# Turning the first entry's tokens beside the plan, and moving the second entry's statistics beside the first head's V and scores

## The chip, the cores and the metric

The kernel runs on one core of a Trainium2 chip. Its engines are TensorE (PE in the profile, its weight loads PEld), VectorE (DVE), ScalarE (ACT), GpSimd (POOL) and SyncE (SP), which issues all loads and stores here. The metric is the device time of one execution in microseconds; less is better.

## The reference

Two entries (B = 2) of 512 tokens of width 1024 attend, with 32 heads of 128, to a context of 1024 rows each. Then a gated memory layer follows. The part that the change touches is the start of the attention:

```python
x = x + tanh(g_xattn) * attention(_layernorm(x), ctx, mask, bias, Wq, Wk, Wv, Wo)
q = (hidden_q @ Wq).reshape(b, lq, h, dh)      # hidden_q: normalised tokens
k = (hidden_kv @ Wk).reshape(b, lk, h, dh)     # hidden_kv: context
v = (hidden_kv @ Wv).reshape(b, lk, h, dh)
score = einsum('bqhd,bkhd->bhqk', q, k) * scale + position_bias
probs = softmax(where(mask, score, -inf))
```

The mask admits only a stretch of keys at the end of each entry's context, which is found at run time.

## The kernel before

**The plan.** The mask of both entries is loaded whole (`mask_all`), VectorE reduces it (`seen`), TensorE sums the result over the partitions, and 16 small operations of VectorE work out where the admitted keys lie (`make_plan`, L1785 to L1808). All engines then branch on the mode. With these inputs all take the mode TIGHT (`attend_tight`): a window of 160 keys per entry, so a context of 320 columns for both entries. The other two modes are in the program and don't run.

**Precision.** Every fp32 operand is split in a high part, which ScalarE copies out as fp32r, and a low part, which VectorE subtracts (`less`, L1029). A product then has three matmuls for each of the 8 chunks of the width, 24 for one projection of one head.

**The start of TIGHT.** A transposed group is half a tile of 128 tokens: four transposes of 128 columns into one bank by TensorE (L1835), a copy by ScalarE (L2662), a subtraction by VectorE (L1029). There are 22: 8 for the tokens of entry 0 (k = 0 to 7), 6 for the context (8 to 13, of which 10 and 11 have 64 rows), 8 for the tokens of entry 1 (14 to 21). All use four banks in turn, and group k waits for the split of group k - 4. In VectorE's program stand, in this order: statistics of entry 0 (`tile_stats`, two `bn_stats` and one aggregate for each of four tiles), split of head 0's k weights, `make_rstd`, the normalising of tiles (`normal`, L1056) with the splits of the groups 0 to 7 between, the splits 8 to 13, the splits of q and v, the split of K, statistics of entry 1 and its `make_rstd`, the split of entry 0's queries, normalising and splitting of entry 1. The normalised tile goes to a place for two tiles (`xn_stage`). TensorE's program has the groups 0 to 13, K and entry 0's queries of head 0, the groups 14 to 21, entry 1's queries, then the heads.

**A head** (`head`, all three engines): TensorE does eight score tiles (L1840; two banks in turn, so tile t waits until VectorE has taken tile t - 2), after each 3 of the 24 matmuls of V (L1849); K of the next head (`fill(0)`); four transposed blocks (`turn_v`, `turn_p`); the next head's queries of entry 0 (`fill(1)`, L2198); the products with V; the next head's queries of entry 1. The score is added to the bias by VectorE (L1394), and ScalarE takes the exponential (L2938). In head 0 the k weights of head 1 are copied and split after the first or second tile. GpSimd adds the masked positions to the bias, for which VectorE makes `hide_n`.

**SyncE's queue.** Gate, mask, k of head 0, x of entry 0 in four tiles; after the plan the context, y (x of entry 1), q and v of head 0, the mask's windows, k of head 1; after the 14th split the bias of head 0, q and v of head 1. The context's addresses come from the plan.

## Time and profile before

| | us |
|---|---|
| median of 3 runs | 1297.95 |
| lowest, highest | 1295.99, 1298.06 |
| profiled execution, its own time | 1298.19 |
| its span | 1296.40 |
| plan's last operation ends | 14.02 |
| entry 1's first group starts | 50.95 |
| entry 1's queries of head 0 start | 60.58 |
| K of head 1 starts (timeline) | 77.57 |
| queries of head 1 start | 82.76 |

The profile is of one execution. Times of the rows are microseconds from the start of the span. PEclk is the clock granted to TensorE as a share of 2.4 GHz. The span up to 82.76 is the start and most of head 0; from there to about 836 come heads 1 to 31, then the output projection and the memory layer.

### The profile page before, as it was taken

What the parts mean: (1) busy time and instruction counts of PE and PEld (TensorE: products, weight loads), DVE (VectorE), ACT (ScalarE), POOL (GpSimd) and SP (SyncE); (2) the same over time, 40 slices, a digit from 0 to 9 for tenths busy, and PEclk for the clock granted to TensorE, in tenths of its full rate; (3) what the DMA queues carried; (4) which work ended last, traced back from release to release, by engine and by line L of the source; (5) the groups of instructions that cost most, each with busy time, mean ns of one, the idle gap of its engine ahead of it and who ended that gap; (6) DMA issues with size and microseconds to landing.
All of it is one profiled execution on the core that took longest, in us unless ns stands there. A gap on an engine that the chain in (4) does not pass through costs nothing.

```text
span 1296.4 us, 19557 instructions
## 1 busy us (share of the span) xinstructions
PE 1234.6 (95%) x6719; PEld 1080.1 (83%) x6719; DVE 768.6 (59%) x1617; ACT 587.3 (45%) x1220; POOL 192.1 (15%) x283
## 2 busy tenths in 40 slices
PE   2799999999999999999999999899999999999986
PEld 2689889899899899899899899778888787788864
DVE  6666666766666666666666666532222573564466
ACT  2355555555555555555555555431111243353533
POOL 0112112112112112112112112000000041002022
PEclk9799999999999999999999999899999999999988
DMA  8244354354354454454464454765555566566623
GB/s 264 62 120 137 105 170 133 108 171 128 113 171 124 118 169 122 118 171 118 119 174 115 121 173 122 222 234 193 190 193 193 193 254 224 195 242 219 229 73 132
DMA packets 195760, 208.45 MB, mean 161 GB/s; under 512 B 14595, under 2 KB 146693, under 8 KB 195525
## 3 DMA queue, kind: packets, MB, share of 16 engines
q1 hardware_dynamic: 195652, 207.12, 51.0%
q8 instruction: 55, 0.90, 0.3%
q14 instruction: 53, 0.43, 0.1%
HBM read 169.33 MB, written 37.75 MB: 160 GB/s over the span
## 4 chain that ended last, share of the span: by engine, by line
PE 92%; DVE 4%; ACT 1%; DMA 1%; issue 1%; DVEq 0%; SPq 0%; ACTq 0%
PE proj_ps L2198 27%; PE turn_ps L2339 10%; PE score_ps L2339 9%; PE turn_ps L1849 9%; PE proj_ps L1849 9%; PE score_ps L1840 6%; PE proj_ps L2339 3%; PE turn_ps L1835 3%; PE score_ps L1835 3%; PE proj_ps L2381 2%; PE head_ps L2258 2%; PE out_ps L2258 2%; PE out_ps L2339 2%; PE head_ps L2339 2%; PE proj_ps L2317 1%; PE head_ps L2371 1%
## 5 line engine op out<-in xcount | busy, mean ns | idle before, releaser
L1029 DVE TENSOR_TENSOR wo_n<-wo_in,wo_n 128x1024 fp32r<-128x1024 f32 x96 | 127.0, 1324 | 219.2 <-ACT wo_n L2662 219.0
L943 POOL TENSOR_TENSOR bias_n<-bias_n,hide_n 128x160 f32<-128x160 f32 x256 | 141.4, 576 | 664.2 <-DMA bias_n<-in_fside_Bx32xSxS_dram 611.8
L2662 ACT ACTIVATE wo_n<-wo_in 128x1024 fp32r<-128x1024 f32 x96 | 101.7, 1059 | 255.5 <-PE out_ps L2339 139.6
L2198 PE MATMUL proj_ps<-xnT_p,wq 128*128 128x512 f32 x768 | 182.7, 394 | 1.4 <-DVE xnT_p L1029 1.4
L2198 PE MATMUL proj_ps<-xnT_p,wq_odd 128*128 128x512 f32 x768 | 181.3, 391 | 0.0
L2198 PEld LDWEIGHTS proj_ps<-xnT_p,wq 128*128 128x128 f32 x768 | 144.0, 189 | 31.5 <-DVE xnT_p L1029 1.8
L2198 PEld LDWEIGHTS proj_ps<-xnT_p,wq_odd 128*128 128x128 f32 x768 | 143.0, 188 | 29.3
L1849 PE MATMUL turn_ps<-ctxT_n,wv 128*128 128x320 f32 x768 | 164.7, 323 | 0.0
L1394 DVE CUSTOM_DVE_ANT_0 probs_n<-score_ps,bias_n 128x160 f32<-128x160 f32 x256 | 79.9, 321 | 125.5 <-PE score_ps L1840 66.2
L2938 ACT ACTIVATE probs_n<-probs_n,row 128x160 f32<-128x160 f32 x256 | 109.4, 428 | 95.1 <-DVE row L1394 94.9
L2339 PE MATMUL turn_ps<-wo_n,oT_in 128*128 128x512 f32 x576 | 148.9, 394 | 0.0
L2339 PE MATMUL score_ps<-wo_n,oT_in 128*128 128x512 f32 x576 | 146.3, 390 | 0.0
L2339 PEld LDWEIGHTS score_ps<-wo_n,oT_in 128*128 128x128 f32 x576 | 108.1, 188 | 22.9
L2662 ACT ACTIVATE qT_p<-proj_ps 128x512 fp32r<-128x512 f32 x64 | 38.2, 597 | 196.1 <-PE proj_ps L2198 196.1
L2339 PEld LDWEIGHTS turn_ps<-wo_n,oT_in 128*128 128x128 f32 x576 | 106.3, 188 | 22.6 <-issue 1.3
L1849 PE MATMUL proj_ps<-ctxT_n,wk 128*128 128x320 f32 x768 | 119.3, 312 | 1.4 <-DVE ctxT_n L1029 1.4
L1840 PE MATMUL score_ps<-kT_n,qT_p 128*128 128x160 f32 x768 | 118.7, 264 | 2.0 <-DVE row L1394 2.0
L1840 PEld LDWEIGHTS score_ps<-kT_n,qT_p 128*128 128x128 f32 x768 | 116.4, 190 | 4.8 <-issue 2.3
L1849 PEld LDWEIGHTS proj_ps<-ctxT_n,wk 128*128 128x128 f32 x768 | 115.3, 190 | 1.7 <-DVE ctxT_n L1029 1.7
L1849 PEld LDWEIGHTS turn_ps<-ctxT_n,wv 128*128 128x128 f32 x768 | 115.8, 192 | 0.0
L964 POOL TENSOR_SCALAR hs_n<-hs_n,scal 128x1024 f32<-128x1024 f32 x8 | 23.2, 2903 | 415.5 <-PE proj_ps L2317 415.5
L1030 DVE SCALAR_TENSOR_TENSOR qT_p<-proj_ps,qT_p 128x512 fp32r<-128x512 f32 x64 | 44.1, 689 | 50.6 <-ACT qT_p L2662 50.2
(237 smaller groups left out, 1630.1 us busy)
## 6 DMA issues: line engine op xcount, KB each, us to landing
wo_in<-in_L_xattn_Wo_dram SPq DMA_DIRECT2D x96, 512.0 KB, 4.3
oT_dram<-oT_n SPq DMA_DIRECT2D x64, 512.0 KB, 3.9
bias_n<-in_fside_Bx32xSxS_dram SPq DMA_DIRECT2D x256, 80.0 KB, 2.2
raw<-in_L_xattn_Wk_dram SPq DMA_DIRECT2D x32, 512.0 KB, 5.0
raw<-in_L_xattn_Wq_dram SPq DMA_DIRECT2D x32, 512.0 KB, 5.5
raw_v<-in_L_xattn_Wv_dram SPq DMA_DIRECT2D x32, 512.0 KB, 4.1
oT_in<-oT_dram SPq DMA_DIRECT2D x32, 512.0 KB, 4.0
oT_in<-oT_dram SPq DMA_DIRECT2D x64, 256.0 KB, 2.7
```

Of the source, the lines that this page charges most:

```text
L943: nc.gpsimd.tensor_tensor(bias_n[:, n, :], bias_n[:, n, :], hide_n[:, n, :], ALU.add).then_inc(bias_masked, 1)
L1029: return V.tensor_tensor(dst, src, hi.bitcast(F32), ALU.subtract)
L1030: return V.scalar_tensor_tensor(out=dst, in0=src, scalar=scale, in1=hi.bitcast(F32), op0=ALU.mult, op1=ALU.subtract)
L1394: V.tensor_tensor_reduce(probs_tile(t), score_half[t % 2][:, 0:KW], bias_n[:, t, :], -1.0, NO_SCORE, ALU.add, ALU.min, negmax_p[:, t:t + 1 ...
L1835: last = pe.transpose(dst[:, n * P:n * P + rows], blk, ident[0:rows, 0:rows])
L1840: mm = pe.matmul(dst, a, b, start=(n == 0), stop=(n == len(pairs) - 1))
L1849: return pe.matmul(dst[:, 0:cols.stop - cols.start], w[m][:, a, c * DH:(c + 1) * DH], src[:, b, c, cols], start=(n == 0), stop=(n == 3 * N ...
L2198: return pe.matmul(dst[:, 0:cols.stop - cols.start], weights[:, a, c * DH:(c + 1) * DH], src[:, b, c, cols], start=(n == 0), stop=(n == 3 ...
L2258: mm = pe.matmul(PV_BANKS[n // 2][:, :], v_n[:, a, 3 * (n // 2), :], pT_n[:, n, h, :], start=(n == 0 and (a, h) == PASSES[0]), stop=(n == ...
L2339: mm = pe.matmul(ACC_ALL[j][:, :], oT_in[:, k % 4, t // 2, a, t % 2 * P:(t % 2 + 1) * P], wo[k % 3][:, b, n * BANK:(n + 1) * BANK], start= ...
L2662: return A.activation(dst, src, ACT.Copy, scale=scale)
L2938: A.activation(probs_tile(t), probs_tile(t), ACT.Exp, bias=negmax_p[:, t:t + 1], scale=-1.0, accum_out=rowsum_p[:, t:t + 1]).then_inc(exp_ ...
```

## The change

What it does in the mode that runs:

- SyncE loads x of entry 0 first, then the mask, q and k of head 0, and y, all ahead of the plan. After the plan come context, mask windows, v, bias (without its wait for the 14th split), k, q, v of head 1. The context is staged in other places (`stage_n`).
- The statistics of entry 0 and its `make_rstd` stand ahead of `make_plan` on VectorE. One operation more makes minus mean times reciprocal deviation.
- ScalarE normalises entry 0 (Identity with a bias and a scale per partition) in place of VectorE. TensorE turns groups 0 and 1, sums the mask, turns groups 2 to 7. The splits of the groups 0 to 7 and of q and k stand on VectorE behind the plan and ahead of the branch.
- After the branch TensorE turns groups 8 to 11, does half of entry 0's queries, groups 12 and 13, the other half, K, V of head 0, two scores, then the groups 14 to 21 in one run in banks of their own, half of entry 1's queries, two scores, the other half. Head 0 then has score tiles 4 to 7 only, with no V between.
- VectorE has statistics of entry 1's four tiles around the splits of queries and K. Tiles 0 and 1 of entry 1 are normalised by ScalarE, 2 and 3 by VectorE, all in place.
- In head 0 the k weights of head 1 come after tile 4.

The core of the diff (the two other modes, which change likewise, are left out):

```diff
-    mask_all = at("mask_all", PT, [P, B, QT, SK], U8)
+    mask_all = at("mask_all", (KQ_K[0] + 4 * KB, 8 * KB), [P, B, QT, SK], U8)
+    stage_n = [at("stage_n", part(C, 24, 8), [P, 2, D]), stage_p[1]]
+        START_NEXT = [proj_ps[1][:], turn_ps[1][:], head_ps[:], out_ps[:]]
...
             scalar_in(G_X, g_xattn, g_in)
+            load_x(0)
             sp.dma_start(mask_all[:, :, :, :], mask.rearrange("b (t p) k -> p b t k", p=P)).then_inc(mask_all_load, DMA)
+            load_weight("q", 0)
             load_weight("k", 0)
-            load_x(0)
+            load_y(1)
             sp.wait_ge(plan_step, PLANNED)
...
-                load_y(1)
-                load_weight_n("q", 0)
-                load_weight_n("v", 0)
                 for b in range(B):
                     sp.dma_start(mask_n[:, b * QT:(b + 1) * QT, :], mask_t[b][:, :, bass.ds(window_key[b], KW)]).then_inc(mask_load, DMA)
-                load_weight_n("k", 1)
-                when(start_lo, 14)
+                load_weight_n("v", 0)
                 for t in range(T):
                     load_bias(0, t)
+                load_weight_n("k", 1)
...
+                if shift:
+                    did(V.scalar_tensor_tensor(out=s(V1), in0=moments[:, half * QT:half * QT + QT, 0], scalar=-1.0, in1=s(RSTD),
+                                               op0=ALU.mult, op1=ALU.mult), wait=False)
...
+            for t in range(QT):
+                x_stats(0, t)
+            make_rstd(norm, 0, std_done, 1, True)
             make_plan()
+            for k in range(LEAD):
+                lead_group(k)
+            weight("q", 0)
+            weight("k", 0)
...
                 for k in range(8, 14):
-                    start_group(k)
-                weight_n("q", 0)
+                    lead_group(k)
                 weight_n("v", 0)
-                kq(0, 0)
                 dve.wait_ge(y_load, DMA)
-                for t in range(QT):
-                    tile_stats(norm, y, t, 1)
-                make_rstd(norm, 1, std_done, 2)
-                kq(0, 1)
-                normal(QT)
-                normal(QT + 1)
+                tile_stats(norm, y, 0, 1)
+                tile_stats(norm, y, 1, 1)
+                kq(0, 1, 0)
+                tile_stats(norm, y, 2, 1)
+                kq(0, 0, 1)
+                tile_stats(norm, y, 3, 1)
+                make_rstd(norm, 1, std_done, 2, True)
+                for t in (2, 3):
+                    normalise(y[:, t, :], y[:, t, :], 1, t).then_inc(xn_again, 1)
+                for k in range(14, 22):
+                    lead_group(k)
                 dve.wait_ge(mask_load, DMA * B)
                 V.tensor_scalar(hide_n[:, :, :], mask_n[:, :, :], 0.0, MASKED, ALU.is_equal, ALU.mult).then_inc(hide_done, 1)
+                for t in range(QT):
+                    score(0, t)
+                kq(0, 2)
                 run_tight(head)
...
-                for k in range(14):
-                    start_group(k)
+                for k in range(8, 12):
+                    lead_group(k)
+                pe.wait_ge(start_lo, 8)
+                for n in range(3 * NC, 9 * NC // 2):
+                    kq(0, n, (None, None, None))
+                lead_group(12)
+                lead_group(13)
+                for n in range(9 * NC // 2, 6 * NC):
+                    kq(0, n, (None, None, None))
                 pe.wait_ge(start_lo, 14)
-                for n in range(6 * NC):
+                for n in range(3 * NC):
                     kq(0, n, (None, None, None))
+                v_mms(0, range(3 * NC))
+                scores(0, 0, True)
+                scores(0, 1, True)
                 for k in range(14, 22):
-                    start_group(k)
+                    lead_group(k)
                 pe.wait_ge(start_lo, 22)
-                for n in range(6 * NC, 9 * NC):
-                    kq(0, n, (None, None, (kq_lo, 1)))
+                for n in range(6 * NC, 15 * NC // 2):
+                    kq(0, n, (None, None, (kq_lo, 2)))
+                scores(0, 2, True)
+                scores(0, 3, True)
+                for n in range(15 * NC // 2, 9 * NC):
+                    kq(0, n, (None, None, (kq_lo, 2)))
                 run_tight(head)
...
             pe.wait_ge(dve_step, INIT_STEPS)
+            pe.wait_ge(ident_done, 2)
+            lead_group(0)
+            lead_group(1)
             pe.wait_ge(seen_done, B)
             pe.matmul(out_ps[:, 0:B * NG], ones[:, :], seen[:, :, :].rearrange("p b n -> p (b n)"), start=True, stop=True).then_inc(seen_ps, 1)
-            pe.wait_ge(ident_done, 2)
+            for k in range(2, LEAD):
+                lead_group(k)
             pe.wait_ge(plan_step, PLANNED)
...
+            def normal(t):
+                act.wait_ge(norm_step, (t // QT + 1) * (STATS_STEPS + RSTD_STEPS))
+                if 2 <= t < QT:
+                    act.wait_ge(start_ps, 2 * (t - 1))
+                A.activation(xn_stage[:, t % 2, :] if t < QT else y[:, t - QT, :], (y0, y)[t // QT][:, t % QT, :], ACT.Identity,
+                             bias=token[:, V1, t:t + 1], scale=token[:, RSTD, t:t + 1]).then_inc(xn_done, 1)
...
+            std_of(0, STATS_STEPS)
+            normal(0)
+            normal(1)
+            for t in range(QT):
+                lead_group(2 * t)
+                lead_group(2 * t + 1)
+                if t < 2:
+                    normal(t + 2)
+            weight("q", 0, (kq_ps, 0))
+            weight("k", 0, (kq_ps, 0))
             act.wait_ge(plan_step, PLANNED)
...
-                weight_n("q", 0)
+                for k in range(8, 14):
+                    lead_group(k)
                 weight_n("v", 0)
-                kq(0, 0)
-                std_of(1)
-                kq(0, 1)
+                kq(0, 1, 0)
+                kq(0, 0, 1)
+                std_of(1, 2 * STATS_STEPS + RSTD_STEPS)
+                normal(QT)
+                normal(QT + 1)
                 for k in range(14, 22):
-                    start_group(k)
+                    lead_group(k)
+                for t in range(QT):
+                    exp(0, t)
                 run_tight(head)
```

## Rows read from the trace of the kernel before

**Rows 1.** The page, part 1: busy time, share of the span, instructions.
```profile
PE 1234.6 (95%) x6719; PEld 1080.1 (83%) x6719; DVE 768.6 (59%) x1617; ACT 587.3 (45%) x1220; POOL 192.1 (15%) x283
```
**Rows 2.** Windows: stretch, length, busy of each engine, PEclk, DMA share, GB/s.
```profile
82.76:106.95 24.19, 24.19 (x148) 21.99 (x146) 15.95 (x40) 13.04 (x33) 3.99 (x8) 1.00 0.54 157
```
**Rows 3.** The chain in order of time: start us, us, what.
```profile
1.19 6.09 DMA mask_all<-in_mask_BxSxS_bk_dram
...
7.39 2.36 DVE seen L1788 x2
...
57.24 1.93 PE score_ps L1835 x8
...
59.83 0.70 DVE xnT_p L1029
...
60.58 7.14 PE proj_ps L2198 x24
...
77.74 3.52 PE proj_ps L1849 x24
```
**Rows 4.** Timeline, plan to branch: start, us, engine, operation, idle before.
```profile
10.58 0.22 DVE L1791 TENSOR_SCALAR found<-out_ps 128x64 f32<-128x64 f32 x1 [0.84 <-PE out_ps L2632]
...
13.86 0.16 DVE L1808 TENSOR_TENSOR plan<-found 128x1 int32<-128x1 f32 x1
...
15.05 1.29 DVE L1040 BATCH_NORM_STATS2 stats<-probs 128x6 f32<-128x512 f32 x2 [1.02 <-issue]
...
16.25 1.96 SPq L762 DMA_DIRECT2D stage_p<-in_ctx_dram  x4
```
**Rows 5.** DMA issues of single stretches: KB, us from issue to landing.
```profile
mask_all<-in_mask_BxSxS_bk_dram SPq DMA_DIRECT2D x1, 1024.0 KB, 6.1
...
stage_p<-in_ctx_dram SPq DMA_DIRECT2D x1, 512.0 KB, 5.1
```
**Rows 6.** Windows of the first loads, columns as in rows 2.
```profile
3.00:4.00 1.00, 0.00 (x0) 0.00 (x0) 0.00 (x0) 0.20 (x1) 0.00 (x0) 1.00 0.94 258
8.00:9.00 1.00, 0.00 (x0) 0.00 (x0) 1.00 (x2) 0.00 (x0) 0.00 (x0) 1.00 1.05 407
```
**Rows 7.** Timeline: warm transposes, entry 1's statistics and root, its first groups.
```profile
30.11 1.06 PE L1835 MATMUL turn_ps<-ident,xn_stage 128*128 128x128 f32 x8 [0.24 <-DVE xn_stage L1056]
...
42.26 1.27 DVE L1040 BATCH_NORM_STATS2 stats<-y 128x6 f32<-128x512 f32 x2
...
47.74 0.21 DVE L1041 BATCH_NORM_AGGREGATE moments<-stats 128x2 f32<-128x12 f32 x1
...
49.19 0.16 DVE L1052 TENSOR_TENSOR token<-token 128x4 f32<-128x4 f32 x1
...
50.95 1.94 PE L1835 MATMUL turn_ps<-ident,xn_stage 128*128 128x128 f32 x8 [4.14 <-DVE xn_stage L1056]
```
**Rows 8.** ScalarE by group (busy, mean ns, idle before), then its timeline.
```profile
L2662 ACT ACTIVATE wk<-raw 128x1024 fp32r<-128x1024 f32 x32 | 33.7, 1053 | 11.3 <-DVE plan L1808 11.3
L2662 ACT ACTIVATE qT_p<-proj_ps 128x512 fp32r<-128x512 f32 x64 | 38.2, 597 | 196.1 <-PE proj_ps L2198 196.1
L2662 ACT ACTIVATE hs_n<-turn_ps,token 128x512 f32<-128x512 f32 x6 | 3.9, 681 | 2.4 <-DVE token L1599 1.8 <-PE turn_ps L2439 0.4
...
68.36 1.28 ACT L2938 ACT_TABLE_LOAD   x1
...
69.65 0.43 ACT L2938 ACTIVATE probs_n<-probs_n,row 128x160 f32<-128x160 f32 x1
```
**Rows 9.** Timeline of head 0: queries' low half, k weights' low half.
```profile
68.44 0.69 DVE L1030 SCALAR_TENSOR_TENSOR qT_p<-proj_ps,qT_p 128x512 fp32r<-128x512 f32 x1
...
71.15 1.29 DVE L1029 TENSOR_TENSOR wk<-raw,wk 128x1024 fp32r<-128x1024 f32 x1 [1.79 <-ACT wk L2662]
```
**Rows 10.** Windows, columns as in rows 2: where TensorE's clock changes.
```profile
36.00:37.00 1.00, 0.98 (x4) 0.98 (x5) 0.78 (x1) 1.00 (x2) 0.00 (x0) 0.65 0.00 0
39.00:40.00 1.00, 1.00 (x6) 1.00 (x5) 0.00 (x0) 0.00 (x0) 0.00 (x0) 0.64 0.30 69
63.00:64.00 1.00, 1.00 (x5) 0.81 (x4) 0.00 (x0) 0.00 (x0) 0.00 (x0) 0.70 0.00 0
```

## Prediction: what the change does to the time

> **What bounds the kernel now.** I read the page first. TensorE is busy 95% of the span [rows 1], so only its idle or half-clock stretches can be won. The windows then show where these are: a head in the steady state, from the first query projection of head 1 at 82.76 us, holds TensorE busy for all of its 24.19 us at full clock [rows 2]. What precedes 82.76 is therefore the only place that the edit can touch, and a microsecond won there should arrive at the end undiminished. The chain in order of time tells what sets 82.76 [rows 3]: the mask's load, the plan, the first entry's tokens, the context, VectorE's statistics of the second entry, that entry's eight turned groups (the last two end at 59.16), their last split, the query projection at 60.58, then head 0's scores with V between them, head 1's K projection, four transposes. TensorE idles 4.14 us before 50.95 [rows 7] because VectorE is late with the statistics, not because there is no work for it: V and the first scores of head 0 stand further down its program. In the last view, the clock by stretch, TensorE falls to 0.5, thus 1.2 GHz, after idle stretches: it falls within 36 to 37 after 1.4 us without work and rises within 39 to 40; it rises again within 63 to 64 [rows 10], and the groups of 50.95 to 59.16 run cold throughout.
>
> **Step 1: x ahead of the mask.** x now takes the mask's place at 1.19. Its 2.1 MB, at 258 GB/s in the first full microsecond and some 407 later [rows 6], are in at about 8.7. The first tile may be there 5.1 after its issue, as a context tile was [rows 5], so at 6.3. Four tiles of statistics take 47.95 - 42.26 = 5.7, 1.42 each [rows 7]. They end at 10.2 if only the last tile's landing counts, at 12.0 if the first one's does. I take 11.3, nearer the second since the landings of one call run together. Root and reciprocal cost 49.35 - 47.95 = 1.4 [rows 7], the added multiply one such small step, 0.2: 12.9.
>
> **Step 2: the plan is later.** TensorE has to turn groups 0 and 1 before it may sum the mask. ScalarE now normalises. No row has Identity with two operands; a copy of 128x1024 takes 1.05 and a tensor scale adds 0.08 on 512 columns [rows 8], so 1.05 to 1.3, taken 1.15. Thus 14.1, plus 1.95 for two cold groups (1.93 for eight transposes [rows 3]): 16.05. The mask lands near 12.4 (1 MB more behind x) and VectorE's two reductions (2.36 [rows 3]), done by 15.3, are hidden under this. Sum to first plan operation 0.84, plan 14.02 - 10.58 = 3.44 [rows 4]: the plan stands at 20.3, not 14.02, 6.3 later. Everything that needs its addresses moves by that.
>
> **Step 3: tokens, weights, context.** Groups 0 to 3 can be turned meanwhile, but no bank is free until VectorE splits, after the plan. Groups 4 to 7 run at TensorE 0.97, ScalarE 0.60, VectorE 0.69, so the eighth split ends at 26.25. q and k split on VectorE to 29.1 (1.05 on ScalarE, up to 1.29 on VectorE [rows 8, 9], q's beginning when ScalarE has its high half at 26.6); entering the branch costs 1.02 [rows 4]: 30.15. SyncE issues the context 16.25 - 14.02 = 2.2 after the plan [rows 4], and it lands 5.1 later [rows 5]: 27.65. Of what SyncE now issues ahead of the plan, x, mask, q, k and y, 6.3 MB at the rates of [rows 6] are through by about 20, so they don't stand before the context; were the plan on time at 14, they would, and y's 2.1 MB would cost the context some 5 us. Behind the context SyncE has the mask windows, v, the bias (no longer held until the 14th split) and k, q, v of head 1: some 9 us of issuing, so v is there about 31 and the bias about 34, and their first users come at 36 and 58. That cover is wide; both edits cost nothing. TensorE turns groups 8 to 11 by 30.65 and does half of entry 0's queries. If the clock rises at about 33 this ends at 34.5. Groups 12 and 13 (0.53 each when warm [rows 7]) are behind it: 35.55; their splits end at 36.9. VectorE is what counts now: v split 38.5, two tiles 41.35, q split 42.05, tile 43.5, k split 44.0, tile 45.4, root 47.0; ScalarE's normalising 48.2. TensorE has the other half of queries, K (3.52), V (3.5) and two scores done by 46.4, so V is hidden, and idles 1.9. Group 14 starts at 48.25, where 50.95 was: 2.7 won.
>
> **Step 4: eight groups in one run.** 8 x 0.97 = 7.8, then 1.42 to the query projection (59.16 to 60.58 [rows 3]): 57.4, so 3.2 won. Banks of their own and two tiles normalised in place remove the wait between the fourth and the fifth group. VectorE makes the hide factors after them and GpSimd masks the bias behind that, 0.5 us a tile; both lie under the query projection of 7 us. Without that cover the first score would wait some 1.5. That stretch takes 7.14 [rows 3] plus two scores, 1.2 half cold: head 0's queries end at 65.75 (before 67.72).
>
> **Step 5: the first head loses its cover.** V no longer lies between its scores. The query's hi and lo halves delay score 4 by 1.5 (the queries end at 60.58 + 7.14 = 67.72 [rows 3], their low half at 69.13 [rows 9]); before, two scores and two pieces of V lay there. Score 5 must wait on VectorE behind the split of head 1's k, itself behind ScalarE's exponential and copy (0.62 and 1.05, then 1.29 [rows 9]): score 4 is taken at 2.7 after the queries' end, the exponential ends at 3.4, the copy at 4.5, the split at 5.8, score 5 is taken at 6.1. Its bank frees score 7, done at 6.8. So K of head 1 starts 6.8 after, where it was 9.85 (67.72 to 77.57). With some 4 us idle I expect half clock there: 5.3 as in the first K (half clock from 36 to 39.7 [rows 10]), not 3.5. The transposes take 1.7, so head 1's queries start 13.8 after: 79.55. Before it was 82.76 - 67.72 = 15.04.
>
> **Sum.** Start of the groups -2.7, their run -0.5, two scores into the query stretch +1.2, head 0's rest -1.2: **-3.2 us**, span 1293.2. The profiled execution was 1298.19 for a span of 1296.40, 1.8 about it, and lies 0.24 above the median 1297.95. The forecast against the median is 1294.8.
>
> The Trainium skill, ScalarE: Activation LUTs, section Table sets, says that identity and copy stand in every table set. The section What ACT_TABLE_LOAD costs puts a switch at 2.66 us with its drain. Here the load takes 1.28 and the exponential starts 1.29 after it [rows 8]: no drain shows, the measurement decides. By the page a switch costs 2.7.
>
> **Rivals.** *A, better:* x's tiles are used as they land (statistics end 10.2, -1.1) and the clock stays up: the groups then pace with VectorE's 0.69 (-1.9), the queries after them win 1.7. With the forecast's -3.2 that is -7.9: 1290.0. Against: after 1.4 idle at 35 the clock fell [rows 10]. Chance 0.17. *B, all eaten:* every term is late, statistics 12.0 (+0.7), the clock at 0.5 through all of entry 0's first half (+1.3) and through all of K (+1.1): -0.1, or 1297.8, and up to -1.5 where one of the three fails to come. In favour: each link passes through VectorE, which has no slack. Chance 0.26. *C, table:* Identity is not in the root's set, so one load is paid before group 0 and one before group 14, 1.28 each [rows 8]: -0.6, 1297.3. By the page named above it would not happen. Chance 0.04. *D, slower:* the mask, now behind 2.1 MB and with q, k and y (3.1 MB) behind it, is served together with these and not in turn. It can be late up to 13.7; each microsecond more moves plan, context and groups. From 16.9 on nothing is won, and after all 6.3 MB at 20.3 it is +3.4: 1301.3. Against: the mask landed 6.1 after issue with k and x behind it [rows 5]. Chance 0.07. *E, not what it says:* the groups' splits come after the plan, so "while the plan is made" holds for four of eight; that is in the forecast.
>
> The Trainium skill, DMA: Bandwidth & Descriptors, section Queues, rings and completion order, says descriptors of one ring are consumed in order while completions are not first in, first out. By that D would be rare.
>
> **Numbers.** Forecast (won 1.5 to 5) 0.46, A 0.17, B 0.26, C 0.04, D 0.07. A measurement of this kernel can tell about 0.2%, 2.6 us. Faster by more: A and 0.7 of the forecast's, 0.49. Within: 0.43. Slower: 0.08. The range takes in A and half of D, 1289.8 to 1299.5.
>
> **What would show it.** In the changed profile: last statistics of x between 10.2 and 12.0; plan's last operation near 20.3; first context transpose after 27; TensorE idle about 2 us before the first group of y near 48; the queries after it near 57.4; head 1's first query matmul near 79.6 with half clock in its K. If TensorE does not wait before y's groups, VectorE was not the bound and step 3 is wrong. A plan behind 22 or a mask behind 13.7 points to D; table loads inside normalising to C. If heads from 1 on don't take 24.19, the claim that the start alone counts fails.

## The result and the profile after

| | before | after |
|---|---|---|
| median, us | 1298.01 (4 runs, 1295.99 to 1298.16) | 1289.11 (4 runs, 1287.93 to 1290.57) |
| profiled execution, its span | 1298.19, 1296.40 | 1290.57, 1288.8 |
| entry 1's first group | 50.95 | 47.81 |
| entry 1's queries of head 0 | 60.58 | 54.25 |
| K of head 1 (timeline) | 77.57 | 66.99 |
| queries of head 1 (timeline) | 82.76 | 73.86 |

The ratio of the times is 0.9935, 95% interval 0.992 to 0.995: faster by 8.9 us (0.7%), where 3.2 were forecast. The time lies 0.7 under the low end of the range. Up to the queries of head 1 the gain is 82.76 - 73.86 = 8.90, as much as the medians differ by. The two profiled executions differ by less, 7.6; why is told at the end of this section.

By part 1 of the page TensorE's matmuls are the same in number, 6719, and take 1230.1 us, 4.5 less than in [rows 1].

The timeline of the kernel after, plan and first normalising (start, us, engine, line, operation, idle before and its releaser), to compare with [rows 4]:

```profile
10.85 0.21 DVE L1048 BATCH_NORM_AGGREGATE moments<-stats 128x2 f32<-128x12 f32 x1
...
12.58 2.34 DVE L1766 TENSOR_REDUCE seen<-mask_all 128x32 f32<-128x1024 int32 x2
...
19.66 0.16 DVE L1786 TENSOR_TENSOR plan<-found 128x1 int32<-128x1 f32 x1
```
```profile
12.70 2.37 ACT L2678 ACTIVATE xn_stage<-probs,token 128x1024 f32<-128x1024 f32 x2 [1.30 <-DVE token L1061]
...
46.43 2.37 ACT L2678 ACTIVATE y<-y,token 128x1024 f32<-128x1024 f32 x2 [1.30 <-DVE token L1061]
...
53.16 1.28 ACT L2953 ACT_TABLE_LOAD   x1
```

The plan ends at 19.82. Between x's last statistics and the mask's reduction VectorE waits for no load, so the mask isn't late. TensorE's timeline, to compare with [rows 3, 7]:

```profile
14.08 1.94 PE L1820 MATMUL score_ps<-ident,xn_stage 128*128 128x128 f32 x8 [14.08 <-ACT xn_stage L2678]
...
27.00 1.94 PE L1820 MATMUL score_ps<-ident,stage_n 128*128 128x128 f32 x8 [2.72 <-DMA stage_n<-in_ctx_dram]
...
47.81 0.63 PE L1820 MATMUL proj_ps<-ident,y 128*128 128x128 f32 x4 [2.13 <-ACT y L2678]
...
51.86 0.66 PE L1820 MATMUL out_ps<-ident,y 128*128 128x128 f32 x4
54.25 3.03 PE L2200 MATMUL proj_ps<-xnT_p,wq 128*128 128x512 f32 x12 [1.73 <-DVE xnT_p L1036]
57.12 0.79 PE L1825 MATMUL score_ps<-kT_n,qT_p 128*128 128x160 f32 x6
57.74 2.93 PE L2200 MATMUL proj_ps<-xnT_p,wq 128*128 128x512 f32 x12
62.09 0.90 PE L1825 MATMUL score_ps<-kT_n,qT_p 128*128 128x160 f32 x6 [1.41 <-DVE qT_p L1037]
63.26 0.56 PE L1825 MATMUL score_ps<-kT_n,qT_p 128*128 128x160 f32 x3 [0.27 <-DVE row L1396]
66.26 0.93 PE L1825 MATMUL score_ps<-kT_n,qT_p 128*128 128x160 f32 x3 [2.44 <-DVE row L1396]
66.99 5.37 PE L1834 MATMUL proj_ps<-ctxT_n,wk 128*128 128x320 f32 x24
...
73.86 5.73 PE L2200 MATMUL proj_ps<-xnT_p,wq_odd 128*128 128x512 f32 x24
```

A group of y takes about 0.6 us here, not 0.97. The windows of the same stretch (columns as in [rows 2]) show the clock granted in full from before the groups through both halves of the queries, and at half only from about 64, after the waits of 1.41, 0.27 and 2.44:

```profile
49.00:50.00 1.00, 1.00 (x8) 0.77 (x8) 0.69 (x2) 1.00 (x3) 0.00 (x0) 1.00 0.00 0
...
60.00:61.00 1.00, 0.68 (x3) 0.21 (x2) 0.00 (x0) 0.29 (x1) 0.49 (x1) 1.00 0.43 82
...
66.00:67.00 1.00, 0.74 (x4) 0.74 (x4) 0.93 (x6) 0.52 (x2) 0.31 (x1) 0.50 0.00 0
```

From head 1 on the heads run as before, 8.9 earlier, and a projection in the memory layer starts at 1249.97, where it was 1259.51 (9.5 earlier; the 0.6 more was not followed). Yet the two profiled spans differ by only 7.6 us. A place behind it takes back 1.9 of the 9.5: two small operations of VectorE, 128 x 2 elements, that last 2.3 us. They end with GpSimd additions that started 0.07 and 0.02 before them. In the kernel before one operation was caught so (1278.12, 2.30 us, GpSimd's at 1278.05).

```profile
1268.31 2.36 POOL L976 TENSOR_TENSOR xs<-xs,hs_n 128x1024 f32<-128x1024 f32 x1 [6.99 <-ACT hs_n L2668]
1272.49 2.34 POOL L976 TENSOR_TENSOR xs<-xs,hs_n 128x1024 f32<-128x1024 f32 x1 [1.82 <-ACT hs_n L2668]
```
```profile
1268.38 2.32 DVE L1578 TENSOR_SCALAR token<-token 128x2 f32<-128x2 f32 x1
1272.51 2.35 DVE L1590 TENSOR_SCALAR token<-token,scal 128x2 f32<-128x2 f32 x1
```

### The profile page after: what moved, and what is told of

The parts are those of the page before. It is cut to its first block, busy times and chain, and to the rows that moved or that the text cites. A ratio compares the mean times of both kernels' runs of the same rounds, so it can differ in the third digit from the quotient of the medians.

```text
span 1288.8 us, 19560 instructions
## 1 busy us (share of the span) xinstructions
PE 1230.1 (95%) x6719; PEld 1075.9 (83%) x6719; DVE 764.0 (59%) x1613; ACT 593.6 (46%) x1226; POOL 191.6 (15%) x283
## 4 chain that ended last, share of the span: by engine, by line
PE 92%; DVE 4%; DMA 1%; ACT 1%; issue 1%; SPq 0%; DVEq 0%
PE proj_ps L2200 27%; PE turn_ps L2341 10%; PE score_ps L2341 10%; PE turn_ps L1834 9%; PE proj_ps L1834 9%; PE score_ps L1825 6%; PE proj_ps L2341 3%; PE score_ps L1820 3%; PE turn_ps L1820 2%; PE proj_ps L2383 2%; PE head_ps L2245 2%; PE out_ps L2245 2%; PE out_ps L2341 2%; PE head_ps L2341 2%; PE proj_ps L2319 1%; PE head_ps L2373 1%
```

## The experiments

Below, "queries" is the start of head 1's queries in TensorE's timeline (before 82.76, after 73.86). Two of the expectations give it by the chain, which puts it at 74.11 in the kernel after. Times are medians, the ratios go against the kernel before on the same chip.

**1. Is it TensorE's idleness before the groups?** My first theory was that the 4.14 us of idleness before 50.95 had cost the clock, and that V, in that gap, kept it up. To the kernel before:

```diff
+                for n in range(16):
+                    pe.matmul(out_ps[:, :], wq_n[0][:, 0, 0:DH], xnT_p[:, 0, 0, 0:S], start=True, stop=True)
```

> The kernel before, with 16 matmuls of 512 columns whose result nobody reads, put where TensorE waits for the second entry's statistics (46.8 to 50.95 us). Theory (the clock is what my forecast got wrong): TensorE stays at full clock, the eight groups run at VectorE's pace, about 7.5 instead of 9.6 us up to the query projection, and that projection takes 5.5 instead of 7.1 us. Head 1's queries then start 3 to 4 us before 82.76, the time is about 1294.5. Rival (the changed kernel gained by its own banks and by normalising in place, not by the clock): no change, 1298, with the projection at 7 us.

Measured: 1297.77 (10 runs), ratio 1.0002 (0.9992 to 1.0012), queries 81.74, so 1.0 earlier in the trace and nothing in the time. TensorE's timeline of that kernel:

```profile
46.24 3.79 PE L2290 MATMUL out_ps<-xnT_p,wq 128*128 128x512 f32 x16
50.56 1.06 PE L1835 MATMUL turn_ps<-ident,xn_stage 128*128 128x128 f32 x8 [0.53 <-DVE xn_stage L1056]
...
54.03 1.06 PE L1835 MATMUL turn_ps<-ident,xn_stage 128*128 128x128 f32 x8 [1.54 <-DVE xn_stage L1056]
56.27 1.94 PE L1835 MATMUL score_ps<-ident,xn_stage 128*128 128x128 f32 x8 [1.17 <-DVE xn_stage L1056]
59.62 2.93 PE L2198 MATMUL proj_ps<-xnT_p,wq 128*128 128x512 f32 x6 [1.41 <-DVE xnT_p L1029]
```

The first six groups ran warm (granted clock 1.00), and it gave little: TensorE waits for VectorE's next tile, 1.54 and 1.17, and by 56 to 57 the clock is at 0.50, so the queries start cold and take 7.12. The theory that a warm start is enough falls. In this execution the warm start was lost again in the run with gaps; the next kernel has the same gaps and didn't lose it.

**2. V ahead and own banks, without the new order of VectorE.** The kernel before with V of head 0 ahead of y's groups (24 matmuls, none in head 0) and the four other banks for these groups:

```diff
-                        v_mms(g, range(3 * t, 3 * t + 3))
+                        if not first:
+                            v_mms(g, range(3 * t, 3 * t + 3))
...
+                v_mms(0, range(3 * NC))
```

> The kernel before, with one part of the change alone: V of head 0 (24 matmuls, 3.5 us) ahead of the second entry's groups, no V between head 0's scores, and the groups in banks of their own. Theory: V does what filler does, so the groups and the queries gain 3 to 4 us, and V is gone from head 0, of whose 5 us some 2 come back as idle time and half clock: 1291 to 1293. Rival (V has no effect on the clock): only what V left behind in head 0 counts, 1296.

Measured: 1293.9 (7 runs, 1292.8 to 1301.42), ratio 0.9985 (0.9963 to 1.0007), unclear by its time; by the profile the queries start at 80.39, 2.4 earlier.

```profile
55.69 0.63 PE L1841 MATMUL proj_ps<-ident,xn_stage 128*128 128x128 f32 x4 [1.54 <-DVE xn_stage L1062]
...
57.92 0.63 PE L1841 MATMUL head_ps<-ident,xn_stage 128*128 128x128 f32 x4 [1.17 <-DVE xn_stage L1062]
...
60.56 5.75 PE L2204 MATMUL proj_ps<-xnT_p,wq 128*128 128x512 f32 x24 [1.57 <-DVE xnT_p L1035]
```

The gaps in the run are those of the first experiment, 1.54 and 1.17, and in both TensorE is busy up to some 0.6 us before the run. Yet here the granted clock stays at 1.00 up to 69, and the queries of entry 1 take 5.75, not 7.12. So gaps of this length did not settle by themselves whether the clock fell, and these runs don't show what else did. The eight groups take 52.21 to 60.56 = 8.35, of which the gaps are 2.7. The rest of head 0 is 80.39 - 66.31 = 14.08 instead of 15.04: half of what the change wins there comes with V's absence.

**3. V back into head 0.** The kernel after, with six of V's matmuls behind each of the scores 4 to 7 and none ahead of the groups:

```diff
+                        if first:
+                            v_mms(g, range(6 * (t - QT), 6 * (t - QT) + 6))
...
-                v_mms(0, range(3 * NC))
```

> The changed kernel with V of head 0 back between head 0's scores (tiles 4 to 7, six matmuls after each). TensorE then idles nearly 6 us before the second entry's groups instead of 2. Theory: the clock falls there, the run of groups up to the queries takes 9 instead of 6.4 us, the queries with their two scores 8 instead of 6.4; in head 0 V fills idle time, which gives back 1 to 2: 1292 to 1293.5. Rival (groups run at 0.6 us each because of their banks whatever the clock): 1289 to 1290, as the changed kernel.

Measured: 1288.7 (4 runs), ratio 0.9931 (0.9914 to 0.9947), queries 74.15, so the expected loss of 3 to 4 us did not come. TensorE now idles 3.50 before the groups, and the clock is at 0.50 for the first of them, but it recovers inside the run:

```profile
48.31 1.08 PE L1820 MATMUL proj_ps<-ident,y 128*128 128x128 f32 x4 [3.50 <-ACT y L2679]
...
51.69 0.60 PE L1820 MATMUL proj_ps<-ident,y 128*128 128x128 f32 x4
```

The run then takes 7.35 instead of 6.44, and what it loses K of head 1 gives back: behind V it takes 3.68, not 5.37. Where V stands is worth nothing net.

Nor can the cold start of this run be put down to the longer wait alone. A kernel of experiment 7, `kq_early`, is the kernel after up to this point, V ahead included, and waits 2.09, as the kernel after does; its run started cold too, and recovered:

```profile
47.25 0.95 PE L1820 MATMUL proj_ps<-ident,y 128*128 128x128 f32 x4 [2.09 <-ACT y L2678]
47.99 1.06 PE L1820 MATMUL turn_ps<-ident,y 128*128 128x128 f32 x4
...
51.13 0.60 PE L1820 MATMUL turn_ps<-ident,y 128*128 128x128 f32 x4
...
54.56 3.01 PE L2200 MATMUL proj_ps<-xnT_p,wq 128*128 128x512 f32 x12 [1.73 <-DVE xnT_p L1036]
```

Its groups take 54.56 - 47.25 = 7.31, and its queries are warm. So the clock at the first group differed between executions with the same wait, a difference worth 0.9; the warm queries came either way. What all this leaves is the gapless run of groups.

**4. The gapless run undone and done alone.** Undone: in the kernel after, VectorE normalises tiles 2 and 3 between the splits again.

```diff
-                for t in (2, 3):
-                    normalise(y[:, t, :], y[:, t, :], 1, t).then_inc(xn_again, 1)
-                for k in range(14, 22):
-                    lead_group(k)
+                for t in range(QT):
+                    lead_group(14 + 2 * t)
+                    lead_group(15 + 2 * t)
+                    if t < 2:
+                        normalise(y[:, t + 2, :], y[:, t + 2, :], 1, t + 2).then_inc(xn_again, 1)
```

> The changed kernel with one thing put back: VectorE normalises tiles 2 and 3 of the second entry between the splits of its groups, not ahead of them. New theory (the eight groups in one unbroken run are what made both the groups and the queries after them short, since VectorE then splits every 0.60 us and TensorE has no gap in which its clock falls): the run up to the queries takes 8.2 instead of 6.4 us, TensorE has gaps of 1 to 1.5 us between pairs of groups, its clock falls to 0.5 and the queries with two scores take 7.8 instead of 6.4 us. Head 1's queries start 3 us later than in the changed kernel, 1292. Rival (V ahead of the groups keeps the clock up whatever follows): 1.7 us later only, 1290.8.

Measured: 1291.53 (4 runs), ratio 0.9953 (0.9937 to 0.997), queries 77.27, 3.4 later. Its timeline:

```profile
51.09 0.63 PE L1821 MATMUL proj_ps<-ident,y 128*128 128x128 f32 x4 [1.46 <-DVE y L1066]
...
53.00 0.91 PE L1821 MATMUL head_ps<-ident,y 128*128 128x128 f32 x4 [0.85 <-DVE y L1066]
53.70 1.06 PE L1821 MATMUL out_ps<-ident,y 128*128 128x128 f32 x4
56.17 4.82 PE L2201 MATMUL proj_ps<-xnT_p,wq 128*128 128x512 f32 x12 [1.41 <-DVE xnT_p L1036]
```

Run of the groups 47.43 to 56.17 = 8.74 (after 6.44), queries with two scores to 64.38 = 8.21 (after 6.42), the half clock lasting to about 60. Not all of the 2.30 in the run is the clock's: VectorE's two normalisations, 0.72 each from start to next start, stood in the kernel after where VectorE waited for ScalarE anyway, and now stand between its splits. That is 1.4; the other 0.9 is VectorE waiting for the half-clock groups behind the second gap. Done alone: in the kernel before, all four tiles normalised in place ahead of the groups, in the old banks, V where it was.

```diff
-                normal(QT)
-                normal(QT + 1)
+                for t in range(QT):
+                    normalise(y[:, t, :], y[:, t, :], 1, t).then_inc(xn_done, 1)
...
-                    if t + 2 < QT:
-                        normal(QT + t + 2)
```

> The kernel before, with all four tiles of the second entry normalised in place by VectorE ahead of the eight groups, which then run unbroken in their old banks; no other part of the change. New theory: the first split waits 1.6 us longer, but eight splits take 4.9 us, so the queries start at 58.5 instead of 60.58, and as the groups are dense, the clock is back before or soon after they end and the queries take 5.5 to 6.3 instead of 7.1: head 1's queries start 2.5 to 3.5 us earlier, 1294 to 1295. Rival (VectorE's sum of work in the stretch is the same, so nothing is gained; the idle ahead of the groups sets the clock): 1297.

Measured: 1294.41 (8 runs), ratio 0.9968 (0.9957 to 0.9979), queries 79.75, 3.0 earlier. Its timeline:

```profile
50.98 1.94 PE L1833 MATMUL turn_ps<-ident,y 128*128 128x128 f32 x8 [4.14 <-DVE y L1056]
...
56.15 1.23 PE L1833 MATMUL score_ps<-ident,y 128*128 128x128 f32 x8
58.97 5.73 PE L2196 MATMUL proj_ps<-xnT_p,wq 128*128 128x512 f32 x24 [1.58 <-DVE xnT_p L1029]
```

TensorE idles 4.14 before the groups, as in the kernel before, and they start cold (1.94 a pair); the fourth pair takes 1.23, the run 58.97 - 50.98 = 7.99 instead of 9.63, and the 24 query matmuls take 5.73 instead of 7.13. VectorE has the same operations as before in this stretch, only in another order. Both directions agree at 3.0 to 3.4 us.

**5. The plan first.** The kernel after with the mask loaded first and the plan made first, entry 0's tokens turned behind it:

```diff
+            load_x(0)
...
+            make_plan()
             for t in range(QT):
                 x_stats(0, t)
             make_rstd(norm, 0, std_done, 1, True)
-            make_plan()
```

> The changed kernel with the plan first: mask ahead of x in SyncE's queue, make_plan ahead of x's statistics on VectorE, the mask's sum ahead of the first turned group on TensorE. Theory (VectorE's sum of work sets the start, so statistics and root must run while the mask is on its way): the plan ends at 14 again, but statistics only begin there, the first group is turned at 22.5 instead of 14, the branch is entered some 5 us later, and the second entry's groups start at 52 to 53 instead of 47.8: 1293 to 1295. Rival (the plan's 5.8 us of delay is itself a loss, as the context needs its addresses): 1288 to 1290.

Measured: 1290.37 (4 runs), ratio 0.995 (0.9932 to 0.9969), queries 75.17: by the trace the early tokens are worth 1.3 us, not the 4 to 5 expected. The times alone can't tell the two kernels apart, as the intervals of the ratios overlap. Group 0 starts only at 22.54, but the groups and half queries behind it find context and weights waiting and the half queries run warm from 32.67: twelve matmuls in 3.01, where the kernel after takes 4.49. So 1.5 us of what the early tokens won there went to the clock. Entry 1's first group starts at 49.08, 1.9 before 50.95 without any early token.

**6. The small operations in the memory layer.** The kernel after with the two operations in another form (the first is shown, L1590 likewise with `coef`):

```diff
-                    step(V.tensor_scalar(s(U), s(U), 0.0, 1.0, ALU.max, ALU.min))
+                    step(V.scalar_tensor_tensor(out=s(U), in0=s(U), scalar=0.0, in1=ones[:, 0:s(U).shape[1]], op0=ALU.max, op1=ALU.min))
```

> The changed kernel with two small operations of its last stage in another form: the clamp of the gate and the final coefficient, which took 2.3 us instead of 0.2 in the profiled execution, each while GpSimd added a tile (2.35 us); the same values are computed as a scalar-tensor-tensor operation with ones as second tensor. Theory (a tensor-scalar operation on SBUF alone waits for GpSimd's running operation): the two take 0.2 us whatever GpSimd does, the spread between executions (1287.9 against 1290.4) goes and the median is 1286 to 1287.5. Rival (any operation of VectorE on SBUF waits): no change, 1288 to 1290.

Measured: 1289.26 (4 runs), ratio 0.9933 (0.9916 to 0.9949). Neither of the two forms escapes; what differs is whether GpSimd's addition of 128 x 1024 is running:

```profile
1268.85 2.34 POOL L976 TENSOR_TENSOR xs<-xs,hs_n 128x1024 f32<-128x1024 f32 x1 [7.37 <-ACT hs_n L2668]
1268.92 2.29 DVE L1578 SCALAR_TENSOR_TENSOR token<-token,ones 128x2 f32<-128x2 f32 x1
...
1273.29 0.22 DVE L1590 SCALAR_TENSOR_TENSOR token<-token,scal,ones 128x2 f32<-128x2 f32 x1
...
1273.86 2.38 POOL L976 TENSOR_TENSOR xs<-xs,hs_n 128x1024 f32<-128x1024 f32 x1 [2.66 <-ACT hs_n L2668]
```

Here the second one comes 0.57 ahead of GpSimd's and takes 0.22. Not every operation of VectorE was held so. In the kernel after, beside a like addition from 1258.93 to 1261.33, a `MAX8` that started at 1259.42 took its usual 0.43, while a `TENSOR_TENSOR` of 128 x 256 at 1260.41 took 1.20, where the same one took 0.42 with GpSimd idle (1263.41). The four times after stand in two pairs, 1287.9 and 1290.3 to 1290.6; that the second catch makes the difference is argued from its 2.1 us, not shown, as only one of them was profiled.

**7. Head 1's weights split earlier.** What is left in head 0 after the change is the wait of 2.44 before the sixth score, for VectorE's split of wk, and K at half clock. First both of head 1's weights moved ahead, k behind the exponential of the second score and q behind that of the fourth:

```diff
-                for t in range(QT):
-                    score(0, t)
+                score(0, 0)
+                score(0, 1)
+                weight_n("k", 1)
+                score(0, 2)
+                score(0, 3)
+                weight_n("q", 1)
```

> The changed kernel with head 1's k and q weights copied and split while TensorE projects the second entry's queries (k after the second score, q after the fourth), not in the midst of head 0's scores. Theory (in the changed kernel the split of k stands between tile 4 and tile 5 and K of head 1 starts 6.5 us after the queries end; TensorE idles 4 us there and its clock falls): K starts 3 us earlier and at full clock, 3.5 instead of 5.2 us; then the shares of the probabilities are the next to be late; head 1's queries start 3 to 4 us earlier: 1285 to 1286.5. Rival (the chain score, exponential, shares was as late as the weights): under 1 us, 1288.5.

Measured: 1288.97 (4 runs), ratio 0.9933 (0.9916 to 0.995), queries 73.75. q's split stands ahead of the queries' last low half on VectorE, so the scores start later (after a wait of 2.71, not 1.41), and K takes 6.02. With its cold first groups, shown above, this execution also lost 0.9. Then k alone:

```diff
+                score(0, 0)
+                score(0, 1)
+                weight_n("k", 1)
+                score(0, 2)
+                score(0, 3)
```

> Head 1's k weights are split after head 0's second score instead of its fifth; q's split stays where it was (during K of head 1). In the changed kernel the first score of the second entry is at 62.09, the next one has a gap of 2.44 us before it because VectorE's running maximum waits behind the split of wk (64.74, 1.23 us), and K of head 1 starts at 66.99 and takes 5.37 at the lower clock. Theory: with the split done in the wait ahead, the four scores run one after another and K starts about 2 us earlier, at 64.5 to 65.3, but it still takes about 5.3 us, since TensorE has idled as before; head 1's queries then come 1.5 to 2 us earlier, unless the split of wq_odd (VectorE 70.34) or kT_n's copy binds, and the time falls to 1287 to 1288. Rival (the run with both splits early gave 73.99 for the queries against 74.11, K took 5.82): K in this place is bounded by the clock whatever comes ahead of it, the earlier K is wholly at the lower clock, and the queries come at 73.5 to 74 and the time stays at 1288.5 to 1289.5.

Measured: 1286.24 (4 runs, 1285.33 to 1287.38), ratio 0.9917 (0.9902 to 0.9932), queries 70.82, 3.0 before those of the kernel after, where 1.5 to 2 were expected. K starts at 64.07, and is still at half clock (5.25). Twice, then, V was divided, 12 matmuls staying ahead of y's groups and 12 going behind the scores 4 to 7:

```diff
-                        if not first:
-                            v_mms(g, range(3 * t, 3 * t + 3))
+                        v_mms(g, range(3 * t, 3 * t + 3))
...
-                v_mms(0, range(3 * NC))
+                v_mms(0, range(3 * NC // 2))
```

> The same, and V of head 0 divided: 12 of its 24 matmuls (128 x 320 columns) stay in the wait ahead of y's groups, the other 12 go back to their place behind the scores of tiles 4 to 7, three after each. Theory (a dense TensorE keeps the higher clock): the run of eight groups stays at the higher clock or recovers as in the kernel with V back (idle ahead 2.7 instead of 2.13), the 12 matmuls cost 12 x 0.147 = 1.8 us at the higher clock beside the scores, in waits of 1.4 to 2.4 us that are there anyway, K of head 1 starts within 0.5 us of 67.0 minus 2 and takes 3.5 to 4.5 us instead of 5.3; head 1's queries at 71.5 to 73 against 74.11, and the time is 1286.5 to 1288, below the changed kernel. Rival: the 12 matmuls run at the lower clock (12 x 0.27 = 3.2 us) and push the scores; the time is 1289 to 1291.

> V divided as in the kernel before this, and both of head 1's k and q weights split early. Theory: as before_this, with q's split off the path behind K; the tiles' second scores wait for qT_p behind q's split (63.69 for the first of them in the run without V divided), now filled with V only after it, so the idle ahead is as long; head 1's queries at 72 to 73.5, 1287 to 1288.5. Rival: no better than the changed kernel, 1289.

Measured: with k early 1287.65 (5 runs), ratio 0.9927 (0.9914 to 0.9941), queries 71.97; with both early 1289.2 (4 runs), ratio 0.9934 (0.9919 to 0.9949), queries 74.29. K is warm in both (3.68), as expected, but TensorE idles 3.50 before y's groups again, and the first of these are cold. With k early, the division brings 1.6 in K. It loses 1.3 to the twelve matmuls of V between the scores, 0.8 in the groups and 0.6 by a later start of the groups, so the queries come 1.15 later than without it. Last, k early with matmuls whose result nobody uses, in the 1.41 us wait:

```diff
+                for n in range(6):
+                    pe.matmul(out_ps[:, :], wq_n[0][:, 0, 0:DH], xnT_p[:, 0, 0, 0:S], start=True, stop=True)
                 run_tight(head)
```

> The kernel k_early with six matmuls of 128 x 512 more (their result is not used) in the wait of 1.41 us that TensorE has before the first score of the second entry (62.16 there). By the rows of the queries (12 in 2.93 to 3.0 us) they take 6 x 0.24 = 1.45 us, so they end at about 62.1, where qT_p's split ends: they are off the path. In the kernel with V divided, K of head 1 ran at the higher clock (3.68 us) behind V's twelve matmuls; here it took 5.25 with the granted clock at 0.63 to 0.50 from 64.5 to 67. Theory (the clock falls because TensorE had its waits at 60.8 to 62.2 and 63.0 to 63.3): with the first wait filled the clock holds through K, which takes 3.5 to 4.3 us, head 1's queries start at 69.2 to 70.2 instead of 70.82, and the time is 1284.8 to 1286 (k_early 1286.2). Rival: K's clock falls as before, since the fall answers to what lay further back (the waits before the groups and before the queries) or to the short matmuls of the scores: K 5.2 us, queries at 70.8 to 71.1, 1286 to 1287.

Measured: 1286.12 (6 runs, 1284.48 to 1287.27), ratio 0.9925 (0.9909 to 0.994), queries 69.37, 1.45 earlier. The two timelines and windows, k_early first:

```profile
62.16 0.90 PE L1826 MATMUL score_ps<-kT_n,qT_p 128*128 128x160 f32 x6 [1.41 <-DVE qT_p L1037]
63.33 0.90 PE L1826 MATMUL score_ps<-kT_n,qT_p 128*128 128x160 f32 x6 [0.27 <-DVE row L1396]
64.07 5.25 PE L1835 MATMUL proj_ps<-ctxT_n,wk 128*128 128x320 f32 x24
```
```profile
60.51 1.52 PE L2298 MATMUL out_ps<-xnT_p,wq 128*128 128x512 f32 x6
62.09 0.90 PE L1826 MATMUL score_ps<-kT_n,qT_p 128*128 128x160 f32 x6
63.26 0.90 PE L1826 MATMUL score_ps<-kT_n,qT_p 128*128 128x160 f32 x6 [0.27 <-DVE row L1396]
64.00 3.71 PE L1835 MATMUL proj_ps<-ctxT_n,wk 128*128 128x320 f32 x24
```
```profile
66.00:67.00 1.00, 1.00 (x6) 1.00 (x5) 0.72 (x4) 1.00 (x5) 0.53 (x2) 0.50 0.32 80
```
```profile
66.00:67.00 1.00, 1.00 (x9) 1.00 (x8) 0.49 (x3) 1.00 (x5) 0.49 (x1) 1.00 0.21 48
```

The theory of the clock held in the one execution profiled: one wait filled, and K is warm, with the same length of idleness before the groups and before the queries as in k_early. In the time it can't be told from k_early: the intervals of the two ratios overlap nearly whole, and the medians, on two chips, are 1286.24 and 1286.12. Both beat the kernel after: k_early's queries start 3.0 earlier in the trace, and its median is 2.9 lower. The two ran on different chips, and by the ratios it is 0.0018, some 2.3 us; their intervals (0.9902 to 0.9932 and 0.992 to 0.995) still overlap.

## Why the prediction was wrong

Three of the four terms had the right sign, and the sum was too small by 5.7 us. The terms of the forecast against the measured ones, from the timeline after:

| term | forecast | measured | won against before |
|---|---|---|---|
| start of y's groups | 48.25 | 47.81 | 3.14 |
| their run to the queries | 9.15 | 54.25 - 47.81 = 6.44 | 9.63 - 6.44 = 3.19 |
| queries and two scores | 8.35 | 60.67 - 54.25 = 6.42 | 7.14 - 6.42 = 0.7 |
| rest of head 0 | 13.8 | 73.86 - 60.67 = 13.19 | 15.04 - 13.19 = 1.85 |

**Steps 1 and 2 held.** x's statistics end at 11.07 (11.3), the root at 12.67 (12.9), the plan at 19.82 (20.3). Identity took 1.23 to 1.24 a tile (1.15), within its bounds. The eighth split ended at 25.63 (26.25).

**Step 3 held in its sum and not in its meaning.** The context landed at 26.9 (27.65), half the queries ended at 34.4 (34.5), the splits of 12 and 13 at 36.8 (36.9), the root at 46.4 (47.0), and TensorE idled 2.13 (1.9) before the groups. But I put the 2.7 us to the early tokens and the order of work together; the run with the plan first shows that the early tokens bring 1.3 of the 3.1, and 1.9 are there without them. That these 1.9 come from ScalarE normalising and from VectorE's new order is argued: neither was undone alone.

**Step 4 is the one that failed, by 2.7 and 1.9 us.** It said "8 x 0.97 = 7.8" and "half cold" for the queries. I had carried the half clock of 50.95 to 59.16 over to the whole of the new run, though the edit takes out its gaps. My own rows could have told otherwise: the clock falls as K of head 0 begins, within 36 to 37, and rises again within 39 to 40, while K runs without a gap [rows 10]. By these rows eight groups without a gap, 7.8 us at half clock, would have been warm by their second half, and the queries behind them too. At full clock a group takes 0.53 [rows 7], less than VectorE's 0.69. The run is then paced by VectorE's splits, and these too are faster than I took: eight of them in 53.51 + 0.68 - 49.31 = 4.88, one per 0.60.

That the gapless run is what made the difference is shown in both directions (4): put into the kernel before it won 3.0, taken out of the kernel after it cost 3.4, of which some 1.4 is VectorE's own work. It doesn't need a warm start: after waits of 4.14 (4), 3.50 (3) and 2.09 (`kq_early`) the run began cold and the queries behind it were warm.

Part of the miss is luck. In the profiled execution of the kernel after the clock was up at the first group after 2.13 of idleness; in `kq_early`, the same kernel up to there, it fell after 2.09 and the run took 0.9 longer. So of the 4.6 us by which step 4 was out, 3.8 don't depend on how the clock stood at the first group. What settles it for a wait of about 2 us, or for gaps of 1.54 and 1.17, which held in one kernel (2) and not in another (1), these runs leave open.

So rival A was nearly the truth: with its clock, though not with its early statistics (it wanted 10.2). Its price of 1290.0 is 0.9 from the time. I gave it 0.17 with the clock's fall after 1.4 of idleness as evidence against [rows 10]; but there too the clock was back before the matmuls ended, which the forecast for y's groups left out.

**Step 5** was right in its mechanism, and each size within about 0.6: K starts 66.99 - 60.67 = 6.3 after the queries' end (6.8), and runs at half clock for 5.2 up to the transposes (5.3). Experiment 7 confirms its two causes one by one, in one profiled execution each: with the split of wk out of the way K comes 2.9 earlier, with the wait filled it is warm.

**The rivals.** B (all late, 1297.8) did not come: no term was late. C: ScalarE's timeline has three table loads up to 66 us, at 0.73 for the gate's tanh, at 3.94 for the root and at 53.16 for the exponential, none at the Identity operations shown above. The Trainium skill, ScalarE: Activation LUTs, section Table sets, says that identity stands in every table set; the trace agrees. D: the mask landed 9.2 after its issue instead of 6.1, but before 12.58, when VectorE took it without a wait; 16.9 was the point from which nothing would be won. E is as forecast: the splits of the first four groups begin at 19.86, after the plan.

**The range** missed by 0.7, since its low end was little more than A's time. Against A the measured terms lose 0.7 at the start of the groups (0.44 for 1.1) and win 0.8 in their run (2.7 for 1.9), 0.2 in the queries (1.9 for 1.7) and 0.6 in head 0's rest, which A left alone.

## What to carry to other kernels

A cold stretch of TensorE in the profile is a state that its surroundings make, not a property of the instructions in it: before costing such a stretch in the changed kernel, ask whether the edit takes out the gaps, and price it at both clocks. Normalise all tiles ahead of a run of transposes rather than between them: here the gaps cost time in the run (1.6 us in the kernel before) and again in the clock of the queries behind it (1.4). Where a wait is short and unavoidable, matmuls nobody needs can keep the clock for the work behind it (5.25 to 3.71 us for one projection, in one profiled execution each), but see that the end of the kernel moves too. And take the clock at the start of a stretch from more than one execution: the same wait went both ways here.

## What was not expected of the hardware

- Sixteen matmuls in the gap kept the clock only until the next gaps of 1.54 and 1.17 us; with V in their place the same two gaps did not lower it. In the kernel after, a wait of 2.13 before the gapless run and of 1.73 behind it did not lower it; in `kq_early` one of 2.09 did. A row with a wait alone doesn't tell whether the clock will fall.
- Back-to-back splits of VectorE (128 x 512) come one per 0.60 us, though each is listed with 0.68.
- A VectorE operation on 128 x 2 elements that takes 0.2 us took 2.29 to 2.35 when it started within 0.1 us after GpSimd's addition of 128 x 1024, in both forms tried; which of them is hit depends on offsets of tenths of a microsecond, and it moves the end of this kernel by 2 us.
